# The first edge stage of a graph network: the next step's features scaled out of the transposes' PSUM banks

## The chip, the cores and the metric

The kernel runs on one core of one Trainium2 chip. The metric is the device time of one execution in microseconds (us). Engines go by short names: PE is TensorE, DVE is VectorE, ACT is ScalarE, POOL is GpSimd, SP is SyncE.

## The reference

Two layers of message passing over 50,000 nodes of 160 features (64 scalars and 32 vectors of 3) and 25,000 edges. The change lies in the edge part of the first layer, which computes, with `h` the normalised node features:

```
xj = h[dst];  s, v = xj[:, :64], xj[:, 64:] as (32, 3)
m0 = s @ Wm_ss * dist + (v . r_vec) @ Wm_vv + s @ Lm_s
m1 = (s @ Wm_sv) (x) r_vec + (v @ Wm_vs) * dist + v @ Lm_v
agg = segment_sum([m0, m1], src)
update = bilinear products of h and agg, with the weights Wu_ss, Wu_vv, Wu_sv, Wu_vs
x1 = x + h + update + linear parts
```

(constant factors left out). `dist` and `r_vec` are four numbers of each edge. The update is linear in `agg`, so the kernel computes it edge by edge, with the source's features and the edge's message, and adds the edges' results into the source's row.

## The kernel before, in words

The stages follow one another: weights, nodes, first edges (`stage_edges0`), second edges, nodes again. `stage_edges0` takes 500 edges at a time, four tiles of 125, in 50 steps. Every engine runs the same pipeline: a step works at once on the group before (`o`, its results go out), the group at hand (`c`, its products), the next (`n`, its features and message are made) and the one after (`n2`, its rows are gathered). The order of each engine's work is written out by hand, and semaphores join the engines.

For the next group, PE turns the gathered rows so that edges lie along the free dimension (line 1022, `turn`, in four parts): the source's scalars, the source's vectors, the target's scalars (twice, one copy below the other), the target's vectors. The parts go through a ring of two PSUM banks, `ps_ring`, which out-rows and messages use as well; `ring_bank` says which bank a part has. ACT copies each part to SBUF (line 954) and counts `ring_freed`. The third part goes to `hT_s` (128 rows), the fourth to `hT_v` (96 rows).

DVE then scales (lines 885 to 892): the lower half of `hT_s` by `dist` in place, `hT_v` by `dist` into `far_v`, and `hT_v` by the edge vector `dirs` into `dir_v`. PE's `message` waits for this (`scaled`) and makes the messages out of `hT_s`, `dir_v`, `far_v` and `hT_v`; DVE's lines 896 and 900 work on them.

For the group at hand the bulk of the work is in outer products of 128 x 1000 elements, both inputs in SBUF. Of 16 scalar products POOL makes 4 (line 810) and DVE 12 (line 874); of 12 vector products POOL makes 8 (line 818) and DVE 4 (line 882). PE sums each with two weight tiles (line 1018). Beside these, DVE weighs 16 PSUM banks of PE (line 908, 128 x 1500, one input in PSUM) and PE sums the results (line 1075); line 1064 makes those banks.

In a step DVE runs the 12 scalar products of the group at hand, then the scaling for the next group, then eight blocks of two weighings each, with its four vector products at the head of blocks 0, 2, 4 and 6. POOL issues eight gathers (lines 800, 802), then four times one accumulating DMA (line 833, which adds a tile's results into memory and waits for the landing of the one before) with two vector products behind it, then four scalar products for the next group. PE waits for each product in a fixed order; the first vector product that it sums is POOL's, the second is DVE's first.

Of the kernel before, what the change touches and what calls it, by code (L numbers as in the profile page):

```python
# [27 lines left out]
ALU = mybir.AluOpType  # L28
ACT = mybir.ActivationFunctionType
AX = mybir.AxisListType  # L30
S0, V0, D = 64, 32, 160
VD = 3 * V0
# [524 lines left out]
def stage_edges0(nc, T, W, sem, N, NT, DR):  # L557
# [11 lines left out]
    GE = TPG * P  # L569
# [14 lines left out]
    def ring_at(c, kind, k):  # L584


        if isinstance(c, int):
            s, at = c - LEAD[kind], RING.index((kind, k))
            exists = lambda step, part: 0 <= step + LEAD[part[0]] < NG
            return sum(exists(step, part) for step in range(-2, s) for part in RING) + sum(  # L590
                exists(s, part) for part in RING[:at])
        first = 1 + LEAD[kind]
        return c * len(RING) + (ring_at(first, kind, k) - first * len(RING))

    def ring_bank(c, b, kind, k):

        if isinstance(c, int):
            return ring_at(c, kind, k) % 2
        return ring_at(2 + b, kind, k) % 2
# [9 lines left out]
    with ExitStack() as ctx:  # L609
# [70 lines left out]
        with nc.Block() as block:  # L680
# [180 lines left out]
            @block.vector  # L861
            def _(dve):
                def compare(c, b):
                    dve.wait_ge(rows_loaded, 16 * (c + 1))
                    mine = T["idx"][:, 0, bass.ds(c * TPG, TPG)]
                    nc.vector.tensor_tensor(same[:, :, :], src_rows[0:P, :, :], bcast(mine, 2, P),
                                            ALU.is_equal).then_inc(same_made, 1)

                def pairs_scalar(c, b, q):
                    if OF["D"][0] == q:  # L870
                        dve.wait_ge(scalar_spread, 192 * (c + 1))
                    out = duo_buffer(dve, c, q)
                    k, m = q // 4, q % 4
                    nc.vector.tensor_tensor(out[:, :, :], bcast(x_s[:, k, :], 1, 2), a_s[:, 2 * m:2 * m + 2, :],  # L874
                                            ALU.mult).then_inc(made_d, 1)

                def pairs_vector(c, b, q):
                    if OF["D"][NS["D"]] == len(SS) + q:
                        dve.wait_ge(vector_spread, 288 * (c + 1))
                    out = duo_buffer(dve, c, len(SS) + q)  # L880
                    i, k, m = q // 4, q % 4 // 2, q % 2
                    nc.vector.tensor_tensor(out[:, :, :], bcast(x_v[:, i, k, :], 1, 2), a_v[:, i, 2 * m:2 * m + 2, :],  # L882
                                            ALU.mult).then_inc(made_d, 1)

                def scale(c, b):

                    dve.wait_ge(ring_freed, ring_at(c, "turn", 3) + 1)
                    dve.wait_ge(attr_loaded, 64 * (c + 1))
                    far_s = hT_s[S0:2 * S0, :]
                    nc.vector.tensor_tensor(far_s, far_s, dist[S0:2 * S0, :], ALU.mult)  # L890
                    nc.vector.tensor_tensor(far_v[:, :], hT_v[:, :], dist[0:VD, :], ALU.mult)
                    nc.vector.tensor_tensor(dir_v[:, :], hT_v[:, :], dirs[:, :], ALU.mult).then_inc(scaled, 1)

                def turn_message(c, b):
                    dve.wait_ge(p1_made, c + 1)
                    nc.vector.tensor_tensor(turn_v[:, :], ps_ring[vector_bank(c, b, 0)][0:VD, 0:GE], dirs[:, :], ALU.mult).then_inc(p1_used, 1)

                def add_message(c, b):
                    dve.wait_ge(p2_made, c + 1)
                    nc.vector.tensor_tensor(aT_v[:, :], ps_ring[vector_bank(c, b, 1)][0:VD, 0:GE], turn_v[:, :], ALU.add).then_inc(msg_made, 1)  # L900

                def weigh(c, b, y):

                    dve.wait_ge(y_made, 16 * c + y + 1)
                    wait_for(dve, y_summed, 16 * c + max(0, y - 2), MOST)
                    a, w = y // 2, ps_y[y % 4][:, 0:GE]
                    by = a_v[:, :, a // 2, :] if y % 2 == 0 else x_v[:, :, a // 4, :]
                    nc.vector.tensor_tensor(prod[y % 3][:, :, :], bcast(w, 1, 3), by, ALU.mult).then_inc(y_used, 1)  # L908

                def step(o, c, n, n2):  # L910
                    if o:
                        compare(*o)
                    if c:
                        for q in range(len(SS)):
                            if SS[q] == "D":
                                pairs_scalar(*c, q)
                    if n:
                        scale(*n)
                    for a in range(8):
                        for q in VV_AT.get(a, ()):  # L920
                            if c and VV[q] == "D":
                                pairs_vector(*c, q)
                        if n and a == P1_USED_AT:
                            turn_message(*n)
                        if n and a == ADD_AT:
                            add_message(*n)
                        if c:
                            weigh(*c, 2 * a)
                            weigh(*c, 2 * a + 1)

                nc.vector.memset(zero[:, :], 0.0).then_inc(zeroed, 1)
                pipeline(dve, step)

            @block.scalar
            def _(act):
                def made_in(c, b, kind, k):

                    act.wait_ge(ring_made, ring_at(c, kind, k) + 1)
                    return ps_ring[ring_bank(c, b, kind, k)]

                def order_vec(c, b):

                    act.wait_ge(gathered[b], 64 * (c + 2 - b))
                    nc.scalar.copy(twin[:, :, :, :], bcast(rows[b][:, :, 1, 0:S0], 2, 2))
                    nc.scalar.copy(vec[:, :, :, :].rearrange("p t k (i u) -> p (t k) i u", i=3),
                                   rows[b][:, :, :, S0:D].rearrange("p t k (u i) -> p (t k) i u", i=3)).then_inc(vec_copied, 1)

                def copy_turned(c, b, k):
                    x = made_in(c, b, "turn", k)
                    if k == 0:  # L950

                        wait_for(act, y_made, 16 * (c - 1), MOST)
                    out = (sT[b][0:S0, :], xT_v[:, :], hT_s[:, :], hT_v[:, :])[k]
                    nc.scalar.copy(out, x[0:(S0, VD, 2 * S0, VD)[k], 0:GE]).then_inc(ring_freed, 1)  # L954

                def copy_message(c, b):
                    x = made_in(c, b, "msg", 0)
                    nc.scalar.copy(sT[b][S0:2 * S0, :], x[S0:2 * S0, 0:GE]).then_inc(ring_freed, 1)

                def copy_sums(c, b):  # L960
                    act.wait_ge(duo_summed, (c + 1) * len(BOTH))
                    nc.scalar.copy(sums[:, :], ps_u[:, 0:GE]).then_inc(u_copied, 1)  # L962

                def copy_vector_sums(c, b):
                    act.wait_ge(y_summed, 16 * (c + 1))
                    nc.scalar.copy(uT_v[:, :], ps_r[0:VD, 0:GE]).then_inc(r_copied, 1)

                def copy_out(c, b, k):
                    x = made_in(c, b, "out", k)
                    h = slice(k % 2 * 2, k % 2 * 2 + 2)  # L970
                    if k >= 2:

                        wait_for(act, added, 16 * (TPG * (c - 1) + 2 * (k - 1)), MOST)
                    out = upd[:, h, :] if k < 2 else total[:, h, 0:D]
                    nc.scalar.copy(out, x[0:P, 0:2 * D].rearrange("p (t d) -> p t d", t=2)).then_inc(ring_freed, 1)

                def step(o, c, n, n2):
                    if o:
                        copy_vector_sums(*o)
                    for q in range(len(SS)):  # L980
                        if q in OUT_AFTER and o:
                            copy_out(*o, OUT_AFTER[q])
                        if q == 8 and n:
                            order_vec(*n)
                        if q in TURN_AFTER and n:
                            copy_turned(*n, TURN_AFTER[q])
                    if n:
                        copy_message(*n)
                    if c:
                        copy_sums(*c)  # L990

                act.wait_ge(zeroed, 2)
                pipeline(act, step)
# [834 lines left out]
```

## Time and profile before

| | |
|---|---|
| Median of 3 runs | 5341.33 us (5340.74 to 5355.43) |
| The profiled execution | 5344.5 us, span 5342.7 us |
| Busy over the span | PE 86%, DVE 75%, POOL 69%, ACT 28% |
| First edge stage | from about 500 to about 3880 us of the span |

A row of a timeline has the start in us from the span's start, the length in us, the engine, the line, the operation, its output and inputs, the shapes, and how many neighbours were merged into the row (`x4`); in brackets stands the idle time before it and what ended that. A length counts from the moment an engine takes an instruction up, so a wait for a port or a resource inside it is in the length. PE is the matmul row; matmuls overlap a little.

### The profile page before, as it was taken

What the parts mean: (1) busy time and instruction counts of PE and PEld (TensorE: products, weight loads), DVE (VectorE), ACT (ScalarE), POOL (GpSimd) and SP (SyncE); (2) the same over time, 40 slices, a digit from 0 to 9 for tenths busy, and PEclk for the clock granted to TensorE, in tenths of its full rate; (3) what the DMA queues carried; (4) which work ended last, traced back from release to release, by engine and by line L of the source; (5) the groups of instructions that cost most, each with busy time, mean ns of one, the idle gap of its engine ahead of it and who ended that gap; (6) DMA issues with size and microseconds to landing.
All of it is one profiled execution on the core that took longest, in us unless ns stands there. A gap on an engine that the chain in (4) does not pass through costs nothing. (4 is left out here: it accounts for less than half of the span.)

```text
span 5342.7 us, 76760 instructions
## 1 busy us (share of the span) xinstructions
PE 4620.6 (86%) x23237; PEld 2121.8 (40%) x23237; DVE 4011.4 (75%) x6065; ACT 1522.3 (28%) x3266; POOL 3683.3 (69%) x2051
## 2 busy tenths in 40 slices
PE   4886799999999999999999999999957777776999
PEld 3664222222222222222222222222246766674665
DVE  4886888888888888888888888888834444445887
ACT  4553011111111111111111111111056666654775
POOL 1223777777777777777777777777557777774666
PEclk9777899999999999999999999999967777787999
DMA  6886767677777767776767677777523333336886
GB/s 193 290 291 201 178 171 178 170 177 171 175 172 173 173 173 174 173 173 173 173 173 173 173 173 173 173 173 173 133 57 63 60 61 62 60 47 224 309 309 227
DMA packets 621652, 901.00 MB, mean 169 GB/s; under 512 B 211382, under 2 KB 564897, under 8 KB 621566
## 3 DMA queue, kind: packets, MB, share of 16 engines
q1 hardware_dynamic: 403663, 813.16, 53.9%
q0 software_dynamic: 214400, 85.00, 11.1%
q10 hardware_dynamic: 3503, 1.79, 0.2%
q8 instruction: 42, 0.69, 0.1%
q14 instruction: 44, 0.36, 0.0%
HBM read 656.85 MB, written 241.31 MB: 168 GB/s over the span
## 5 line engine op out<-in xcount | busy, mean ns | idle before, releaser
L818 POOL TENSOR_TENSOR e_duoP<-e_x_v,e_a_v 128x1000 f32<-128x1000 f32 x400 | 1067.4, 3027 | 22.6 <-PE e_ps_u L1018 21.6
L1018 PE MATMUL e_ps_u<-e_duoD,t_w_pair 128*64 128x500 f32 x3200 | 824.1, 616 | 187.8 <-DVE e_duoD L882 184.0
L874 DVE TENSOR_TENSOR e_duoD<-e_x_s,e_a_s 128x1000 f32<-128x1000 f32 x600 | 704.7, 1216 | 163.9 <-PE e_ps_u L1018 155.6
L908 DVE TENSOR_TENSOR e_prod<-e_ps_y,e_a_v 128x1500 f32<-128x1500 f32 x400 | 683.6, 1709 | 92.3 <-PE e_ps_r L1075 88.9
L810 POOL TENSOR_TENSOR e_duoP<-e_x_s,e_a_s 128x1000 f32<-128x1000 f32 x200 | 469.9, 2350 | 406.5 <-PE e_ps_u L1018 348.3
L908 DVE TENSOR_TENSOR e_prod<-e_ps_y,e_x_v 128x1500 f32<-128x1500 f32 x400 | 681.9, 1705 | 0.0
L1018 PE MATMUL e_ps_u<-e_duoP,t_w_pair 128*64 128x500 f32 x2400 | 626.8, 615 | 16.6 <-POOL e_duoP L810 16.3
L833 POOL DMA_INDIRECT x<-e_total,e_put x200 | 459.5, 2298 | 250.3 <-DMA x<-e_total,e_put 123.6
L1064 PE MATMUL e_ps_y<-e_sT,t_w_vec 64*128 64x500 f32 x1600 | 461.4, 666 | 10.6 <-DVE e_prod L908 10.5
L1075 PE MATMUL e_ps_r<-e_prod,t_sum_x 128*32 128x500 f32 x2400 | 448.9, 638 | 8.3 <-DVE e_prod L908 7.4
L882 DVE TENSOR_TENSOR e_duoD<-e_x_v,e_a_v 128x1000 f32<-128x1000 f32 x200 | 442.0, 2210 | 0.0
L1075 PE MATMUL e_ps_r<-e_prod,t_sum_a 128*32 128x500 f32 x2400 | 415.5, 595 | 28.8 <-DVE e_prod L908 28.8
L962 ACT COPY e_sums<-e_ps_u 128x500 f32<-128x500 f32 x50 | 28.8, 576 | 1371.2 <-PE e_ps_u L1018 1371.2
L1018 PEld LDWEIGHTS e_ps_u<-e_duoD,t_w_pair 128*64 128x64 f32 x3200 | 197.0, 138 | 514.7 <-DVE e_duoD L882 260.5
L800 POOL DMA_INDIRECT e_rows<-h,e_ends x200 | 331.1, 1656 | 96.1 <-issue 68.3
L802 POOL DMA_INDIRECT e_rows<-h,e_ends x200 | 351.0, 1755 | 61.0 <-issue 61.0
L890 DVE TENSOR_TENSOR e_hT_s<-e_hT_s,e_dist 64x500 f32<-64x500 f32 x50 | 245.9, 4917 | 174.0 <-ACT e_hT_v L954 174.0
L1269 DVE BATCH_NORM_STATS2 e_stat<-e_x1r 125x6 f32<-125x160 f32 x200 | 50.2, 313 | 434.2 <-DMA e_x1r<-x,e_starts 434.2
L1239 POOL DMA_INDIRECT e_x1r<-x,e_starts x200 | 278.9, 1395 | 93.0 <-POOL e_starts L1236 46.3
L479 POOL TENSOR_TENSOR n_hit<-n_same,t_earlier 125x1000 f32<-125x1000 f32 x50 | 106.7, 2134 | 292.7 <-DVE n_same L431 292.7
L1018 PEld LDWEIGHTS e_ps_u<-e_duoP,t_w_pair 128*64 128x64 f32 x2400 | 129.4, 137 | 443.3 <-issue 251.5
L1517 PE MATMUL e_ps<-e_same,e_mid_s 125*96 125x125 f32 x400 | 114.3, 383 | 207.8 <-DVE e_hid L1309 207.8
(201 smaller groups left out, 8094.6 us busy)
## 6 DMA issues: line engine op xcount, KB each, us to landing
e_a_v<-a_v SPq DMA_DIRECT2D x600, 250.0 KB
e_a_s<-a_s SPq DMA_DIRECT2D x400, 250.0 KB
e_x_v<-x_v SPq DMA_DIRECT2D x300, 250.0 KB
e_x_s<-x_s SPq DMA_DIRECT2D x200, 250.0 KB
n_pre<-agg SPq DMA_DIRECT2D x49, 768.0 KB, 6.7
n_odd<-agg_odd SPq DMA_DIRECT2D x49, 768.0 KB, 7.6
agg<-e_zero SPq DMA_DIRECT2D x200, 187.5 KB
agg_odd<-e_zero SPq DMA_DIRECT2D x200, 187.5 KB
```

Of the source, the lines that this page charges most:

```text
L800: pool.indirect_dma_start(rows[b][:, j, 0, :], None, DR["h0"], bass.IndirectOffsetOnAxis(ends[b][:, 0, j:j + 1], 0)).then_inc(gathered[b], 16)
L802: pool.indirect_dma_start(rows[b][:, j, 1, :], None, DR["h0"], bass.IndirectOffsetOnAxis(ends[b][:, 1, j:j + 1], 0)).then_inc(gathered[b], 16)
L810: nc.gpsimd.tensor_tensor(out[:, :, :], bcast(x_s[:, k, :], 1, 2), a_s[:, 2 * m:2 * m + 2, :], ALU.mult).then_inc(made_p, 1)
L818: nc.gpsimd.tensor_tensor(out[:, :, :], bcast(x_v[:, i, k, :], 1, 2), a_v[:, i, 2 * m:2 * m + 2, :], ALU.mult).then_inc(made_p, 1)
L833: pool.indirect_dma_start(DR["x1"], bass.IndirectOffsetOnAxis(put[:, j:j + 1], 0), total[:, j, :], None, compute_op=ALU.add).then_inc(adde ...
L874: nc.vector.tensor_tensor(out[:, :, :], bcast(x_s[:, k, :], 1, 2), a_s[:, 2 * m:2 * m + 2, :], ALU.mult).then_inc(made_d, 1)
L882: nc.vector.tensor_tensor(out[:, :, :], bcast(x_v[:, i, k, :], 1, 2), a_v[:, i, 2 * m:2 * m + 2, :], ALU.mult).then_inc(made_d, 1)
L908: nc.vector.tensor_tensor(prod[y % 3][:, :, :], bcast(w, 1, 3), by, ALU.mult).then_inc(y_used, 1)
L1018: ins = nc.tensor.matmul(ps_u[half, 0:GE], T["w_pair"][:, first + n, :], x[:, n, :], start=(q == 0), stop=(q == len(BOTH) - 1))
L1064: nc.tensor.matmul(ps_y[y % 4][:, 0:GE], T["w_vec"][part, a, :], sT[b][part, :], start=True, stop=True).then_inc(y_made, 1)
L1075: ins = nc.tensor.matmul(ps_r[32 * i:32 * i + 32, 0:GE], w, prod[y % 3][:, i, :], start=(y == 0), stop=(y == 15))
L1239: pool.indirect_dma_start(x1r[b][:, j, :], None, DR["x1"], bass.IndirectOffsetOnAxis(starts[b][:, j:j + 1], 0)).then_inc(gathered[b], 16)
```

## The change

The three scalings take their features from the PSUM banks of the transposes and no longer from ACT's copies. The first waits for the copy of the third part, the other two for that of the fourth; all still come behind ACT's copies of the same banks. ACT's copy of the third part writes only the upper 64 rows; the copy of the fourth stays as it is.

```diff
                 def scale(c, b):
 
+                    turned_s, turned_v = (ps_ring[ring_bank(c, b, "turn", k)] for k in (2, 3))
+                    dve.wait_ge(attr_loaded, 64 * (c + 1))
+                    dve.wait_ge(ring_freed, ring_at(c, "turn", 2) + 1)
+                    nc.vector.tensor_tensor(hT_s[S0:2 * S0, :], turned_s[S0:2 * S0, 0:GE], dist[S0:2 * S0, :], ALU.mult)
                     dve.wait_ge(ring_freed, ring_at(c, "turn", 3) + 1)
-                    dve.wait_ge(attr_loaded, 64 * (c + 1))
-                    far_s = hT_s[S0:2 * S0, :]
-                    nc.vector.tensor_tensor(far_s, far_s, dist[S0:2 * S0, :], ALU.mult)
-                    nc.vector.tensor_tensor(far_v[:, :], hT_v[:, :], dist[0:VD, :], ALU.mult)
-                    nc.vector.tensor_tensor(dir_v[:, :], hT_v[:, :], dirs[:, :], ALU.mult).then_inc(scaled, 1)
+                    nc.vector.tensor_tensor(far_v[:, :], turned_v[0:VD, 0:GE], dist[0:VD, :], ALU.mult)
+                    nc.vector.tensor_tensor(dir_v[:, :], turned_v[0:VD, 0:GE], dirs[:, :], ALU.mult).then_inc(scaled, 1)
...
-                    out = (sT[b][0:S0, :], xT_v[:, :], hT_s[:, :], hT_v[:, :])[k]
-                    nc.scalar.copy(out, x[0:(S0, VD, 2 * S0, VD)[k], 0:GE]).then_inc(ring_freed, 1)
+                    out = (sT[b][0:S0, :], xT_v[:, :], hT_s[0:S0, :], hT_v[:, :])[k]
+                    nc.scalar.copy(out, x[0:(VD if k % 2 else S0), 0:GE]).then_inc(ring_freed, 1)
```

## Rows read from the trace of the kernel before

**Rows 1.** Busy time of each engine, clock, DMA share, GB/s, by stretch.
```profile
640.93:3767.53 3126.60, 2911.31 (x13632) 853.08 (x13630) 2670.76 (x1786) 348.23 (x611) 2405.67 (x1216) 0.96 0.71 173
```

**Rows 2.** Waits of PE, 700 to 4000 us: total us, times, longest us.
```profile
PE e_ps_u L1018 <- DVE e_duoD L882: 170.3, 49, 3.7
```

**Rows 3.** Timeline of DVE, one step and the start of the next.
```profile
1972.28 5.16 DVE L890 TENSOR_TENSOR e_hT_s<-e_hT_s,e_dist 64x500 f32<-64x500 f32 x1 [3.17 <-ACT e_hT_v L954]
...
1978.63 1.19 DVE L882 TENSOR_TENSOR e_duoD<-e_x_v,e_a_v 128x1000 f32<-128x1000 f32 x1
...
1997.33 4.50 DVE L882 TENSOR_TENSOR e_duoD<-e_x_v,e_a_v 128x1000 f32<-128x1000 f32 x1
...
2038.38 5.17 DVE L890 TENSOR_TENSOR e_hT_s<-e_hT_s,e_dist 64x500 f32<-64x500 f32 x1 [3.17 <-ACT e_hT_v L954]
```

**Rows 4.** Instructions of one line: count, ns shortest/median/longest, first and last start.
```profile
L890 DVE TENSOR_TENSOR e_hT_s<-e_hT_s,e_dist x50: 676/5164/5186, 519.1 to 3767.5; 64x500 f32<-64x500 f32 x50
L908 DVE TENSOR_TENSOR e_prod<-e_ps_y,e_a_v x400: 1698/1706/1722, 582.3 to 3868.4; 128x1500 f32<-128x1500 f32 x134
L896 DVE TENSOR_TENSOR e_turn_v<-e_ps_ring,e_dirs x50: 674/675/675, 526.7 to 3779.9; 96x500 f32<-96x500 f32 x50
```

**Rows 5.** Timeline of POOL, the same step.
```profile
1971.58 5.30 POOL L818 TENSOR_TENSOR e_duoP<-e_x_v,e_a_v 128x1000 f32<-128x1000 f32 x2
1979.04 2.67 POOL L833 DMA_INDIRECT x<-e_total,e_put  x1 [2.15 <-DMA x<-e_total,e_put]
1980.98 5.36 POOL L818 TENSOR_TENSOR e_duoP<-e_x_v,e_a_v 128x1000 f32<-128x1000 f32 x2
...
1994.16 2.00 POOL L833 DMA_INDIRECT x<-e_total,e_put  x1 [0.19 <-issue]
1995.42 5.34 POOL L818 TENSOR_TENSOR e_duoP<-e_x_v,e_a_v 128x1000 f32<-128x1000 f32 x2
```

**Rows 6.** Timeline of DVE and POOL, the second step.
```profile
568.48 12.17 DVE L891 TENSOR_TENSOR e_far_v<-e_hT_v,e_dist 96x500 f32<-96x500 f32 x1
568.83 11.28 POOL L818 TENSOR_TENSOR e_duoP<-e_x_v,e_a_v 128x1000 f32<-128x1000 f32 x5
```

**Rows 7.** Timeline of PE, the step of rows 3.
```profile
1975.17 1.06 PE L1018 MATMUL e_ps_u<-e_duoP,t_w_pair 128*64 128x500 f32 x4
1979.88 1.61 PE L1018 MATMUL e_ps_u<-e_duoD,t_w_pair 128*64 128x500 f32 x4 [3.65 <-DVE e_duoD L882]
...
1985.45 1.00 PE L1045 MATMUL e_ps_ring<-e_hT_s,t_w_msg_s 128*64 128x500 f32 x2
...
1992.90 1.04 PE L1075 MATMUL e_ps_r<-e_prod,t_sum_a 128*32 128x500 f32 x6
...
2005.72 1.11 PE L1064 MATMUL e_ps_y<-e_sT,t_w_vec 64*128 64x500 f32 x4 [0.59 <-DVE e_prod L908]
```

**Rows 8.** Timeline of PE after the last scaling.
```profile
3848.37 1.06 PE L1018 MATMUL e_ps_u<-e_duoD,t_w_pair 128*64 128x500 f32 x4 [1.82 <-DVE e_duoD L882]
```

**Rows 9.** Timeline of POOL and DVE, another step's last run and next scaling.
```profile
2460.55 5.35 POOL L818 TENSOR_TENSOR e_duoP<-e_x_v,e_a_v 128x1000 f32<-128x1000 f32 x2
...
2503.52 5.15 DVE L890 TENSOR_TENSOR e_hT_s<-e_hT_s,e_dist 64x500 f32<-64x500 f32 x1 [3.17 <-ACT e_hT_v L954]
```

**Rows 10.** Timeline of PE and DVE, the last step with a scaling (from 3767.53).
```profile
3771.79 1.06 PE L1018 MATMUL e_ps_u<-e_duoD,t_w_pair 128*64 128x500 f32 x4 [0.20 <-DVE e_duoD L882]
...
3776.98 1.00 PE L1045 MATMUL e_ps_ring<-e_hT_s,t_w_msg_s 128*64 128x500 f32 x2
...
3784.43 1.04 PE L1075 MATMUL e_ps_r<-e_prod,t_sum_a 128*32 128x500 f32 x6
...
3789.23 5.21 DVE L882 TENSOR_TENSOR e_duoD<-e_x_v,e_a_v 128x1000 f32<-128x1000 f32 x1
```

**Rows 11.** Timeline of POOL, a step's second accumulating issue, first and last of 47.
```profile
647.79 2.57 POOL L833 DMA_INDIRECT x<-e_total,e_put  x1 [2.25 <-DMA x<-e_total,e_put]
...
3708.42 2.01 POOL L833 DMA_INDIRECT x<-e_total,e_put  x1 [3.13 <-DMA x<-e_total,e_put]
```

## The prediction

> **What bounds the kernel now.** I read the busy time by stretch first, then what TensorE (PE) waits for, then the timelines of single steps. From the third scaling to the last, 47 steps of the first edge stage take 3126.6 us, 66.52 each, with PE busy 2911 of it at a mean granted clock of 0.96 [rows 1]. PE sets the pace, so what it waits for is what a step can lose. In the list of its waits one row stands out: 49 times, up to 3.7 us, it waits for VectorE's product of line 882, 170 us in all [rows 2].
>
> The timeline of the step that begins at 1972.28 shows why. (Times below are us after this start, where VectorE (DVE) issues line 890.) Line 890 takes 5.16 us there [rows 3], although an unhindered one takes 0.68 [rows 4]. GpSimd (POOL) had started two vector products back to back at -0.70; they end at 4.60 [rows 5], and DVE's instruction ends 0.56 behind them. So a DVE product of two SBUF inputs that comes while POOL multiplies waits, and not for one POOL product but for the whole unbroken run: in the second step line 891 took 12.17 us behind a run of five [rows 6]. DVE's first vector product (line 882) then starts at 6.35, and PE, free at 3.95, stands for 3.65 us until 7.60 [rows 3, 7]. What follows runs at the lower of the two clock levels for a while: the four matmuls behind the stall take 1.61 us, against 1.06 at 2.4 GHz [rows 7, 8].
>
> There is a second place, and it matters more for the sum. DVE's third vector product (line 882 at 25.05) meets POOL's fourth run (23.14 to 28.48) and takes 4.50 us [rows 3, 5]. DVE works on without a break from there, PE waits 0.59 us for it at 33.44 [rows 7], and the next scaling starts 37.62 us after the end of that run [rows 3, 5]. In another step of the same kind the distance is again 37.62: run from 2460.55 to 2465.90, next scaling at 2503.52 [rows 9]. The shortest of the 47 steps, at 66.1 us, are of this kind: DVE and POOL keep them from being shorter, however early PE comes through its first part.
>
> **The change, part by part.** *The three scalings.* Same count, same shapes, but one input now comes from PSUM. Such a product is not held up by POOL: line 908, also PSUM times SBUF, took 1.698 to 1.722 in all 400 of the one kind, spread over all that POOL does in a step, and line 896, of the size in question, 0.674 to 0.675 in all 50 [rows 4]. The bounds for each scaling are 0.67 (line 896) and 5.2 (line 890's maximum, if they were still held [rows 4]); I take the near end, as no product with a PSUM input shows the far one. The first scaling now waits only for the third transposed bank and ends before 0. The other two wait, as now, for the fourth copy and run from 0 to about 1.2 (they are 1.19 apart from the next product today: 5.16 to 6.35 [rows 3]). The copy of the third bank writes 64 rows instead of 128, at the same 500 columns a row: nothing. The banks are held no longer than now: PE's next write into them already waits for the scalings.
>
> *What is late next.* DVE now asks for its first vector product at 1.2 instead of 6.35. It has two SBUF inputs, and POOL's run began at -0.70. So the wait moves on to it: it starts to work when the run ends at 4.60 and ends 1.07 later (POOL run end 28.48, third product's end 29.55 [rows 3, 5]), at 5.67. PE starts at 5.74 instead of 7.60: of 5.2 us taken from the scalings 1.86 arrive. PE's stall falls to about 1.8. One such stall is in this trace, 1.82 us for the same cause, and the four matmuls behind it took 1.06: the clock had stayed up [rows 8].
>
> *The rest of the step.* From PE's start behind the first product to line 1075's fourth sum took 12.64 us in the last step, which runs at the high clock there [rows 10]; from that sum to DVE's third product it is 4.43 (20.62 to 25.05 [rows 3, 7]). So this product is asked for at 5.74 + 12.64 + 4.43 = 22.81, instead of 25.05.
> POOL comes earlier too. Its second run starts 1.26 behind an accumulating DMA issue where nothing holds it (21.88 to 23.14 [rows 5]), but at 6.76 it was held by line 882 and started at 8.70 instead of 8.02. That line is over by then now, so all later runs move up 0.68, if the landing that the issues wait for allows: the fourth to 22.46, ending at 27.80. In the typical step DVE comes 0.35 us too late and waits for the fourth run as before. The last step shows just this: product asked for at 21.70 after its scaling, held 5.21 us [rows 10]. The step then lasts 27.80 + 37.62 = 65.42, which is 1.10 below the mean of 66.52.
> Where DVE comes first, PE alone sets the step: 66.10, less 1.86, less 0.38 of slow clock (5.57 us from line 1018 to line 1045, 5.19 in the last step [rows 7, 10]), less the stall of 0.59: 63.27, a gain of 3.25.
>
> *How often which.* The run's place hangs on the accumulating issue, which waits for a landing: in the 47 steps it comes 5.4 to 7.7 behind the scaling (first 6.86, last 7.74 [rows 11]), median near 6.8, in 12 of them later than 7.1. I estimate 9 steps in which DVE comes first (those 12, less some in which the clock falls all the same and PE is late), and 38 behind the run, at about 1.2, as the early issues are among them.
>
> **Sum.** 38 x 1.2 + 9 x 3.25 = 75 us, and 1 us in the second step, where the first product will wait for the run of five in place of line 891 (end 581.2 instead of 582.4 [rows 6]). The profiled execution's 5344.5 less 76 is 5268.5; the median of the timed runs lies 3.2 below it, so 5266.
>
> **Rivals.**
> *DVE first in most steps.* The margin is 0.35 us of 23. If the issues wait longer, or PE comes through faster, the third product slips in ahead of POOL's fourth run: 47 x 3.25 + 1 = 154, 5187. For it: a quarter of the steps lie there already. Against it: the typical one does not.
> *The fourth run stays.* If the landings and not line 882 set POOL's pace, the run ends at 28.48 as now and no step gets under 66.1: 47 x 0.42 + 1 = 21, 5320. For it: the issues often wait for landings; against it: the stretch between issue and second run is 1.9, elsewhere 1.26 [rows 5].
> *DVE gets between POOL's two products.* Held behind one product only, the first vector product would end before PE is free at 3.95, there would be no stall, and the third would come at 21.0, ahead of the run. PE's steps would last 63.27 - 1.75 = 61.5: 47 x 5.0 + 1 = 236, 5105. Against it stands the run of five [rows 6]. The Trainium skill ("SBUF — State Buffer", Summary: rules for kernel authors) speaks for it: the second of the two to issue blocks fully until the first finishes. By that rule the hold would be one instruction long; the trace disagrees, with holds of two and of five.
> *Slower: the clock falls twice.* Behind the third product PE would stand some 2 us in three pieces within 5 us (it arrives earlier than now, and DVE hardly so). If the clock falls there as well, it costs up to what it costs now: 4% below full, so 8% of the time at half, 5.3 us a step, 2.7 us of work [rows 1]. Less the 0.6 us of slack at 33.44 it is 2.1, against 1.1 gained: 47 us slower, 5388. It decides once more than 1.7 us a step are lost. Against it: the clock stayed up at 1.82 in one piece [rows 8].
> *It does nothing.* If a PSUM input did not free a product from POOL, all stays: 5341. Lines 908 and 896 speak against it [rows 4].
>
> **How the numbers follow.** Forecast 0.62, DVE first 0.18, the run stays 0.08, between the products 0.04, slower 0.04, nothing 0.04. This kernel's measurement tells about 0.3%, 16 us, from no change. Faster takes the forecast, DVE first, between and half of "the run stays": 0.88; the other half and "nothing" 0.08; slower 0.04. The forecast's own span is 5240 to 5293 (all steps behind the run: 47 x 1.0 + 1). The range goes down to "DVE first", 5180, and up short of "the run stays", to 5312.
>
> **What would show it.** Lines 887 to 893 near 0.68 each with no POOL in their way; the first line 882 near 4.5 us; PE's wait for it near 1.8 in place of 3.65; line 882's third near 5 us in most steps and 1.2 in some, steps of 65.4 and 63.3 to match; a granted clock above 0.96. Scalings of 5 us, a first product of 2 us, or all steps of one length would prove me wrong.

## The result and the profile after

The kernel after takes **5302.16 us** (six runs, 5284.16 to 5327.40) against 5341.03 for the kernel before on the same chip: ratio 0.9924, 95% interval 0.9895 to 0.9953, so 39 us faster by the medians (25 to 56 by the interval) where 75 were forecast. The profiled execution (5327.4 us, span 5325.6) is the longest of the six; it is only 17.1 us below the profiled one of before.

In the kernel after, the scalings are lines 890, 892 and 893, and the lines of PE are one higher (1019, 1065, 1076 for 1018, 1064, 1075); in the other kernels below lines are off by up to three, and operation and tiles tell which one is meant. The page's busy time, and then the stretch from the third scaling to the last (columns as in [rows 1]):

```profile
PE 4597.6 (86%) x23237; PEld 2115.3 (40%) x23237; DVE 4092.1 (77%) x6065; ACT 1521.2 (29%) x3266; POOL 3669.7 (69%) x2051
```

```profile
647.90:3751.20 3103.30, 2887.42 (x13632) 845.48 (x13630) 2750.00 (x1786) 347.18 (x612) 2385.96 (x1216) 0.97 0.71 175
```

A product is *asked for* where its row starts and *held* where the row is longer than the 1.19 us that it takes alone; a *run of POOL* is a series of its products without a gap between them.

47 steps now take 66.03 us each (66.52 before). PE is busy 2887.4 us and so stands still for 215.9; before it was 2911.3 and 215.3 [rows 1]. So the change has removed slow clock, 24 us of it, and in sum not one microsecond of waiting. DVE's busy share rose from 75% to 77%, since time in which a product is held counts as busy. The scalings do what they should, yet PE's wait for line 882, in sum shorter than before (135.5 us against 170.3), has become more frequent and its longest longer (first by line, as [rows 4]; then PE's wait, as in [rows 2], where it came 49 times, up to 3.7):

```profile
L890 DVE TENSOR_TENSOR e_hT_s<-e_ps_ring,e_dist x50: 681/681/682, 525.8 to 3749.9; 64x500 f32<-64x500 f32 x50
L893 DVE TENSOR_TENSOR e_dir_v<-e_ps_ring,e_dirs x50: 661/664/665, 527.2 to 3751.9; 96x500 f32<-96x500 f32 x50
L882 DVE TENSOR_TENSOR e_duoD<-e_x_v,e_a_v x200: 1179/2986/11603, 578.2 to 3846.0; 128x1000 f32<-128x1000 f32 x100
```

```profile
PE e_ps_u L1019 <- DVE e_duoD L882: 135.5, 71, 4.4
```

Times below count from the start of line 892 in their step, which lies where the scaling began before. The steps are of three kinds, and DVE's third vector product tells them apart:

| kind | steps | third product asked for | it takes | mean step |
|---|---|---|---|---|
| held by POOL's fourth run | 33 | 22.9 to 25.4 | 4.0 to 6.2 | 65.43 |
| passes | 4 | 22.9 to 23.4 | 1.19 | 63.41 |
| held by three POOL products | 10 | 22.8 to 23.4 | 8.9 to 9.6 | 69.07 |

The third kind was in none of the steps before. One of them, from 1041.55 on (timelines of DVE, POOL and PE of the kernel after):

```profile
1042.73 4.60 DVE L882 TENSOR_TENSOR e_duoD<-e_x_v,e_a_v 128x1000 f32<-128x1000 f32 x1
...
1064.46 9.32 DVE L882 TENSOR_TENSOR e_duoD<-e_x_v,e_a_v 128x1000 f32<-128x1000 f32 x1
...
1063.89 1.99 POOL L833 DMA_INDIRECT x<-e_total,e_put  x1 [0.87 <-issue]
1065.14 5.34 POOL L818 TENSOR_TENSOR e_duoP<-e_x_v,e_a_v 128x1000 f32<-128x1000 f32 x2
1069.71 3.00 POOL L810 TENSOR_TENSOR e_duoP<-e_x_s,e_a_s 128x1000 f32<-128x1000 f32 x1
...
1047.39 1.06 PE L1019 MATMUL e_ps_u<-e_duoD,t_w_pair 128*64 128x500 f32 x4 [1.78 <-DVE e_duoD L882]
...
1073.84 1.93 PE L1019 MATMUL e_ps_u<-e_duoD,t_w_pair 128*64 128x500 f32 x4 [4.21 <-DVE e_duoD L882]
```

The first part is as forecast: first product 4.60, PE's stall 1.78, the matmuls behind it at full clock. Then DVE asks for its third product at 1064.46, 0.68 *ahead* of POOL's fourth run but 0.57 behind the start of the accumulating issue that precedes it, and gets nowhere until 1073.8. For POOL's scalar product (line 810) now follows the run without a gap: PE, some 2 us earlier than before, has already freed its buffer (at about 28.2, ahead of the run's end at 28.9). PE stands for 4.21 us, and what follows runs at the lower clock (1.93). So it is in all ten: PE stands for 3.8 to 4.5 us there, and between 28 and 46 us of the step the granted clock is 0.88 on the mean of the ten, against 1.00 in every other step.

In three of the four steps that pass, DVE asks before that issue begins, in the fourth 0.20 us after its start. One of the three (same views, from 2162.02 on); line 810 follows the fourth run just as closely, but nobody waits for it:

```profile
2184.94 1.19 DVE L882 TENSOR_TENSOR e_duoD<-e_x_v,e_a_v 128x1000 f32<-128x1000 f32 x1
...
2185.36 2.63 POOL L833 DMA_INDIRECT x<-e_total,e_put  x1 [1.57 <-issue]
2187.25 5.37 POOL L818 TENSOR_TENSOR e_duoP<-e_x_v,e_a_v 128x1000 f32<-128x1000 f32 x2
2191.83 5.35 POOL L810 TENSOR_TENSOR e_duoP<-e_x_s,e_a_s 128x1000 f32<-128x1000 f32 x2
```

### The profile page after: what moved, and what is told of

Same layout as the page of the kernel before. It is cut to its first block and busy times, and to the rows that moved or that the text cites. A ratio compares the mean times of both kernels' runs of the same rounds, so it can differ in the third digit from the quotient of the medians.

```text
span 5325.6 us, 76760 instructions
## 1 busy us (share of the span) xinstructions
PE 4597.6 (86%) x23237; PEld 2115.3 (40%) x23237; DVE 4092.1 (77%) x6065; ACT 1521.2 (29%) x3266; POOL 3669.7 (69%) x2051
## 5 line engine op out<-in xcount | busy, mean ns | idle before, releaser
L1019 PE MATMUL e_ps_u<-e_duoD,t_w_pair 128*64 128x500 f32 x3200 | 808.9, 606 | 150.1 <-DVE e_duoD L882 146.2
L810 POOL TENSOR_TENSOR e_duoP<-e_x_s,e_a_s 128x1000 f32<-128x1000 f32 x200 | 489.0, 2450 | 391.6 <-PE e_ps_u L1019 368.5
L882 DVE TENSOR_TENSOR e_duoD<-e_x_v,e_a_v 128x1000 f32<-128x1000 f32 x200 | 743.6, 3718 | 0.0
L833 POOL DMA_INDIRECT x<-e_total,e_put x200 | 432.6, 2163 | 266.0 <-DMA x<-e_total,e_put 112.2
L1065 PE MATMUL e_ps_y<-e_sT,t_w_vec 64*128 64x500 f32 x1600 | 450.5, 652 | 24.4 <-DVE e_prod L909 24.2
L1065 PEld LDWEIGHTS e_ps_y<-e_sT,t_w_vec 64*128 64x128 f32 x1600 | 130.6, 194 | 365.8 <-issue 207.6
```

The lines of the kernel that those rows point to most:

```text
L810: nc.gpsimd.tensor_tensor(out[:, :, :], bcast(x_s[:, k, :], 1, 2), a_s[:, 2 * m:2 * m + 2, :], ALU.mult).then_inc(made_p, 1)
L833: pool.indirect_dma_start(DR["x1"], bass.IndirectOffsetOnAxis(put[:, j:j + 1], 0), total[:, j, :], None, compute_op=ALU.add).then_inc(adde ...
L1019: ins = nc.tensor.matmul(ps_u[half, 0:GE], T["w_pair"][:, first + n, :], x[:, n, :], start=(q == 0), stop=(q == len(BOTH) - 1))
L1065: nc.tensor.matmul(ps_y[y % 4][:, 0:GE], T["w_vec"][part, a, :], sT[b][part, :], start=True, stop=True).then_inc(y_made, 1)
```

## The experiments

The theory after the result: the change works, and the ten long steps eat up half of its gain. Rivals: the change is not what gains at all; DVE's greater share of work is the limit; the clock. Each run is compared with the kernel before on its own chip.

**One scaling back in SBUF.** The edge-vector scaling reads ACT's copy again.

```diff
-nc.vector.tensor_tensor(dir_v[:, :], turned_v[0:VD, 0:GE], dirs[:, :], ALU.mult)
+nc.vector.tensor_tensor(dir_v[:, :], hT_v[:, :], dirs[:, :], ALU.mult)
```

> One of the three scalings, the last (dir_v), takes its input from the copy in SBUF again; the other two stay on PSUM. Theory (a product of two SBUF inputs is held until POOL's unbroken run of vector products ends, one with a PSUM input is not): the last scaling is held from about 0.6 to the end of POOL's first run near 4.7 and takes about 4.6 us, the first vector product follows unhindered in 1.2 us and ends where it ended before the change, PE's wait for it is back at 3.6 us, and the whole is back at about 5341. Rival (the gain comes from the earlier start of the scalings or from two scalings fewer on the shared port): about two thirds of the measured gain stay, about 5315.

Measured: 5284.7 us, ratio 0.9875 (0.9853 to 0.9896). Both missed. The hold does move to this scaling (by line; then PE's timeline, one step):

```profile
L893 DVE TENSOR_TENSOR e_dir_v<-e_hT_v,e_dirs x50: 666/4669/11475, 521.4 to 3717.1; 96x500 f32<-96x500 f32 x50
```

```profile
1562.62 1.06 PE L1019 MATMUL e_ps_u<-e_duoD,t_w_pair 128*64 128x500 f32 x4 [2.37 <-DVE e_duoD L882]
```

but only one scaling and the product stand behind the run's end, not three and the product as before, so PE stalls for 2.37 us and not 3.65; there the expectation was added up wrongly. With a longer first stall this kernel is still no slower than the kernel after: PE and DVE come 0.6 us later to the second place, and one step of 47 is of the long kind instead of ten. That was the first sign that arriving early there is what costs.

**The third product a block earlier**, in the kernel after and, as a control, in the kernel before.

```diff
-for q in VV_AT.get(a, ()):
+for q in {0: (1,), 2: (4,), 3: (7,), 6: (10,)}.get(a, ()):
```

> The changed kernel, and DVE issues its third vector product (of four) one block earlier, ahead of weighings 6 and 7 instead of behind them; the order of PE, POOL and the DMAs is as it was. Theory (what keeps the gain small is the third product, held by POOL's fourth run in 32 of 47 steps, for 4 to 6 us, and in 10 steps for 9 us by that run and a scalar product behind it): asked for near 18.8 it waits for the third run only, until about 21.5, and is done before PE needs it; no step is longer than 64, all lie near 63.3 as the few steps did in which DVE came first, 47 x 3.2 = 150 below before, about 5190. Rival (the gain is small because PE's first stall of 1.8 us remains and the clock falls): the time stays near 5300.

> The kernel before, with the third vector product of DVE one block earlier as in the run beside this one, and the scalings on SBUF as they were. Theory: PE's stall of 3.65 us and the slower clock behind it stay, and they set most steps; only the 0.59 us of wait for DVE late in the step goes, in about a third of the steps: 5 to 20 us below before, 5321 to 5336. If instead the place of the third product is worth as much without the change as with it, about 110 us should go: 5230.

Measured: 5189.31 us, ratio 0.9714 (0.9698 to 0.9730), and 5317.59, ratio 0.9959 (0.9942 to 0.9976). By the ratios the two edits are worth 41 and 22 us alone and 153 together. In the first, steps last 63.1 to 64.9 and the longest wait for a vector product is 1.8 us; in the second the first stall of 3.7 stays and so do steps of 66.09 (PE's wait in the one and in the other):

```profile
PE e_ps_u L1019 <- DVE e_duoD L882: 83.8, 48, 1.8
```

```profile
PE e_ps_u L1018 <- DVE e_duoD L882: 170.4, 47, 3.7
```

The rival falls: the first stall of 1.8 us is still there, and the time is 5189 all the same. So the change frees more than it could bring home: the second place takes it away.

**POOL's accumulating issues behind each pair of products**, not ahead, so that its runs come earlier against DVE's products.

```diff
-if o:
-    targets(*o)
-    scatter(*o, 0)
...
-if o and j in (2, 4, 6):
-    scatter(*o, j // 2)
+if o and j == 2:
+    targets(*o)
+if o and j in (2, 4, 6, 8):
+    scatter(*o, j // 2 - 1)
```

> The changed kernel, and POOL issues each accumulating DMA behind a pair of vector products instead of ahead of it, so that its first run begins behind the gathers, some 3 us earlier against DVE. Theory: the run ends near 1.5 to 3, DVE's first vector product near 2.5 to 4, PE's first wait of 1.8 us shrinks to under 0.5; the later runs move up as well (second about 5.6 to 11, fourth about 20 to 25.5), so the third product, asked for near 21, is held to about 26.5, close to when PE needs it: steps of 62 to 63, about 5341 - 47 x 4 = 5150. If the first run waits for the vector inputs' landing instead, it begins no earlier and the time stays near 5300.

Measured: 5240.01 us, ratio 0.9810 (0.9792 to 0.9828), 90 short of the expectation. In 19 of 47 steps it is now the *fourth* vector product that waits, over 6.5 us each, and these steps last 67.6 against 62.8 of the rest. One of them (DVE, POOL, PE):

```profile
902.97 8.57 DVE L881 TENSOR_TENSOR e_duoD<-e_x_v,e_a_v 128x1000 f32<-128x1000 f32 x1
...
901.66 1.99 POOL L833 DMA_INDIRECT x<-e_total,e_put  x1 [0.19 <-issue]
902.91 7.56 POOL L810 TENSOR_TENSOR e_duoP<-e_x_s,e_a_s 128x1000 f32<-128x1000 f32 x3
...
911.59 1.94 PE L1018 MATMUL e_ps_u<-e_duoD,t_w_pair 128*64 128x500 f32 x4 [5.31 <-DVE e_duoD L881]
```

It is the same mechanism at another place: an issue, then three scalar products in a row.

**POOL's scalar products wait for DVE's third product.** This takes the third POOL product out of the hold and leaves the order of all work as it was.

```diff
+if c:
+    wait_for(pool, made_d, c[0] * len(OF["D"]) + NS["D"] + 3, MOST)
+    waits_alone(pool, T)
```

> The kernel after, with one wait more: POOL starts its first scalar product (line 810) only when DVE's third vector product is done. Theory (ten of the 47 steps last 69.1 us because this product is held behind a run of three, POOL's fourth run and the scalar product that follows it without a gap): the hold ends with the fourth run, near 29.0, so these steps last about 29.0 + 37.6 = 66.6, 2.5 us less; the four that pass ahead of the run stay at 63.4 and the rest near 65.4. Ten times 2.5 makes 25 us: 5302 - 25 = 5277, no hold above 7 us, no step above 67. Rival (the accumulating issue before the run causes the long hold by itself, and it would last as long without the third product): 5302 and the long steps stay, or slower by POOL's wait, 5310.

Measured: 5258.00 us, ratio 0.9851 (0.9826 to 0.9876). The theory holds: no hold above 7.22 us, no step above 67.2, the mean step 65.38 instead of 66.03. In such a step (DVE, POOL) the hold ends with the fourth run, and DVE releases POOL:

```profile
2168.57 7.16 DVE L885 TENSOR_TENSOR e_duoD<-e_x_v,e_a_v 128x1000 f32<-128x1000 f32 x1
...
2168.07 1.99 POOL L833 DMA_INDIRECT x<-e_total,e_put  x1 [1.53 <-issue]
2169.32 5.35 POOL L818 TENSOR_TENSOR e_duoP<-e_x_v,e_a_v 128x1000 f32<-128x1000 f32 x2
2176.13 2.32 POOL L810 TENSOR_TENSOR e_duoP<-e_x_s,e_a_s 128x1000 f32<-128x1000 f32 x1 [1.46 <-DVE e_duoD L885]
```

By the ratios (0.9924 and 0.9851, each with an interval of some 15 us either way) that is 39 us below the kernel after, where 25 were expected; 30 of them are in the 47 steps of the profiled runs. The rival, by which the issue alone makes the long hold, falls.

**More work for DVE**, 0.67 us ahead of weighing 7, into a buffer that nobody reads.

```diff
+extra = sb("e0_extra", [NP, 1, GE])
...
+if y == 7:
+    nc.vector.tensor_tensor(extra[:, :, :], bcast(w, 1, 1), by[:, 0:1, :], ALU.mult)
```

> The kernel after, with an extra DVE product of 0.67 us (a third of a weighing, one input in PSUM, into a buffer that nobody reads) ahead of weighing 7, so that the third vector product is asked for 0.68 later and PE frees POOL's buffer that much later. Theory (the race around POOL's fourth run decides, not DVE's amount of work): the four short steps are lost (4 x 2 = 8 us), of the ten long ones most fall back to the typical length, as line 810 then comes behind a gap (7 x 3 = 21 us gained), the typical ones stay, since their product is held until the run's end anyway: 5302 + 8 - 21 = about 5289. Rival (DVE's work is on the path in every step): 47 x 0.67 = 31 us slower, 5333.

Measured: 5297.42 us, ratio 0.9925 (0.9902 to 0.9948), the same as the kernel after. The rival, 31 us slower, falls: in most steps DVE's time ahead of the third product is covered by POOL's fourth run. But my count missed too. Eleven steps are long. In one of them DVE asks 0.22 *behind* the run's start and is held for 8.44 all the same (DVE, POOL):

```profile
1593.80 8.44 DVE L883 TENSOR_TENSOR e_duoD<-e_x_v,e_a_v 128x1000 f32<-128x1000 f32 x1
...
1593.58 5.36 POOL L819 TENSOR_TENSOR e_duoP<-e_x_v,e_a_v 128x1000 f32<-128x1000 f32 x2
1598.46 2.71 POOL L811 TENSOR_TENSOR e_duoP<-e_x_s,e_a_s 128x1000 f32<-128x1000 f32 x1
```

What makes a step long is therefore not when DVE asks, once it asks too late to pass, but whether the fourth run ends after PE has freed POOL's buffer (near 28.2 where the clock has stayed up): then the scalar product closes up to the run. The traces bear this out without an exception: in the kernel after, the scalar product starts before the run has ended in all ten long steps, and 0.07 to 2.45 us behind its end in all 33 typical ones.

**Another order of the products.** PE sums two of POOL's before DVE's first. All four of DVE's products change their places. Its first weighing now comes ahead of them, and so has to wait itself for the load of the vector inputs (`vector_spread`), which the first product did until now.

```diff
-SS, VV = "PPPPDDDDDDDDDDDD", "PDPPDPPDPPDP"
+SS, VV = "PPPPDDDDDDDDDDDD", "PPDPPDPPDPPD"
...
+if y == 0:
+    dve.wait_ge(vector_spread, 288 * (c + 1))
...
-for q in VV_AT.get(a, ()):
+for q in {1: (2,), 3: (5,), 4: (8,), 7: (11,)}.get(a, ()):
```

> The kernel after with the order of the vector products changed so that PE sums two of POOL's before DVE's first (PPD four times over), DVE's first one a block later, behind two weighings, its third a block ahead of its use. Theory (PE's first stall of 1.8 us is the wait for a product held until POOL's first run ends at 4.6): PE goes on with POOL's second product at about 4.8, stands 0.8 instead of 1.8, the clock stays up, and DVE's first product, asked for at 4.5, ends near 5.8, before it is summed: steps near 61.8 to 62.2, against 63.56 in the run with the third product early, so 47 x 1.5 = 70 below its 5189: 5120. Rival (the wait moves on to another product, as it did in the change itself): 5189 or more.

Measured: 5457.66 us, ratio 1.0225 (1.0197 to 1.0252): slower than the kernel before. A wait did move, to one that the expectation left out. POOL's first run waits for the load of its input (48 times, 184 us in all; DVE's weighings wait for it too, 22 times, 41 us), and PE for POOL (93 times, 142 us), in this step twice (POOL, PE):

```profile
2660.85 4.57 POOL L818 TENSOR_TENSOR e_duoP<-e_x_v,e_a_v 128x1000 f32<-128x1000 f32 x2 [3.78 <-DMA e_a_v<-a_v]
...
2663.20 1.06 PE L1021 MATMUL e_ps_u<-e_duoP,t_w_pair 128*64 128x500 f32 x4 [1.90 <-POOL e_duoP L818]
2665.47 1.88 PE L1021 MATMUL e_ps_u<-e_duoP,t_w_pair 128*64 128x500 f32 x4 [1.22 <-POOL e_duoP L818]
```

Why the load comes so late in this order stays open. As several things change at once here, this run speaks neither for nor against the account of the holds.

**Both moves, and then POOL's scalar products behind DVE's fourth product.** First the issues behind the pairs together with the third product a block earlier; then a wait as above, for the fourth product (`+ 4`).

> POOL's accumulating issues behind each pair of products instead of ahead (as in the run that took 5240), and DVE's third vector product one block earlier (as in the run that took 5189). Theory (both stalls are holds behind POOL's unbroken runs, and PE alone needs about 61.5 us a step): with the first stall and the third product's hold gone, 47 x (66.0 - 61.5) = 212 us below the kernel after, 5090, if the fourth product isn't held long; where it is, as in half the steps of the first of these runs (PE stood 4 to 6 us near 38), 47 x 0.5 x 5 = 118 us of it is lost again, 5208. Rival (the gain of the earlier third product doesn't add to that of the earlier runs): 5240.

> The kernel with POOL's accumulating issues behind its pairs and DVE's third product a block early (it took 5200), with one wait more: POOL starts its first scalar product only when DVE's fourth vector product is done. In that kernel this product was held 7.1 to 8.0 us in 14 of 47 steps, behind POOL's fourth accumulating issue and three scalar products in a row, and those steps last 67 to 70, the others about 62. Theory (the run of three costs it): the 14 steps come down to about 62.5, 14 x 5.5 = 77 us: 5200 - 77 = 5123; POOL's fourth scalar product waits for PE until 46 in any case, so the later start costs nothing. Rival (the wait moves the same work of POOL behind the next gathers, and its next first run comes later than DVE's first product): no gain, 5200 or more.

Measured: 5199.98 us, ratio 0.9751 (0.9710 to 0.9792), and with the wait **5048.62**, ratio 0.9467 (0.9452 to 0.9483). The first has 13 steps (I had counted 14) of 67.8 with the fourth product held over 6.5 us; the rest last 62.3. In the second no fourth product is held that long, and the steps last 60.3 to 62.3, mean 60.71: more than the 77 us expected, since the other steps became shorter as well. Its 47 steps, in the columns of [rows 1], and its fourth product with POOL behind it:

```profile
619.60:3472.88 2853.28, 2789.39 (x13636) 844.92 (x13632) 2637.66 (x1787) 347.45 (x611) 2368.64 (x1216) 1.00 0.76 190
```

```profile
2230.42 1.19 DVE L884 TENSOR_TENSOR e_duoD<-e_x_v,e_a_v 128x1000 f32<-128x1000 f32 x1
...
2231.94 9.19 POOL L810 TENSOR_TENSOR e_duoP<-e_x_s,e_a_s 128x1000 f32<-128x1000 f32 x4 [3.57 <-DVE e_duoD L884]
```

PE stands still for 64 us instead of 216, and its granted clock is 1.00, which takes another 98 us off its busy time. POOL works as much as before (2369 us); only its place has changed.

**The same without the change**: all three edits, the scalings from SBUF.

> The kernel of the run that took 5049 (issues behind the pairs, third product a block early, POOL's scalar products behind DVE's fourth) without the change itself: the three scalings read ACT's copies in SBUF again. Theory (the change takes the hold off the scalings, and how much of it arrives depends on what else is late): POOL's first run ends near 2.66 there, so the first scaling is held until about 3.2, the other two and the first product follow at 4.4, and PE, free at 3.95, starts it at about 5.6 instead of without a wait: 1.7 a step and some slower clock, 47 x 2.1 = 99 us, 5148. Rival (the change is worth what it was worth alone, 39 us): 5088. Second rival (the other edits do it all): 5049.

Measured: 5174.75 us, ratio 0.9672 (0.9649 to 0.9694). Both rivals fall. By the ratios the change, worth 41 us alone, is worth 109 here; its steps are 63.05 us without it and 60.71 with it. The scaling is held, PE stalls, the clock falls (DVE, POOL, PE; one step of 62.4):

```profile
2091.23 3.49 DVE L892 TENSOR_TENSOR e_hT_s<-e_hT_s,e_dist 64x500 f32<-64x500 f32 x1 [3.14 <-ACT e_hT_v L956]
...
2089.61 4.57 POOL L818 TENSOR_TENSOR e_duoP<-e_x_v,e_a_v 128x1000 f32<-128x1000 f32 x2
...
2097.19 1.93 PE L1020 MATMUL e_ps_u<-e_duoD,t_w_pair 128*64 128x500 f32 x4 [2.00 <-DVE e_duoD L884]
```

## Why the prediction was right or wrong

**The scalings**: right. 0.661 to 0.682 in all 150 against 0.67, under whatever POOL did. The Trainium skill says that a VectorE instruction with at most one SBUF input, outside its two-port modes, does not contend with GpSimd ("SBUF — State Buffer", Who interferes with whom); the trace agrees, with 0.682 us as the longest.

**The hold moves on to the first product**: right. 4.60 (forecast 4.5), PE starts at 5.84 (5.74) and stalls for 1.78 (1.8). That the clock stays up behind the stall came true in part. In 39 of the 47 steps the four matmuls behind it take 1.06, as forecast; in the other 8 they take 1.46 to 1.82, the clock falling among them. What I left out is that PE then waits 0.66 more for the first weighing (0.26 or less in those 8). In 24 of the 39 the clock falls behind that second, short wait, with these rows (PE, the step from 1566.24):

```profile
1572.07 1.06 PE L1019 MATMUL e_ps_u<-e_duoD,t_w_pair 128*64 128x500 f32 x4 [1.78 <-DVE e_duoD L882]
1573.79 1.89 PE L1076 MATMUL e_ps_r<-e_prod,t_sum_x 128*32 128x500 f32 x6 [0.66 <-DVE e_prod L909]
1575.61 1.89 PE L1065 MATMUL e_ps_y<-e_sT,t_w_vec 64*128 64x500 f32 x4
```

In the other 15 the group of line 1076 takes 1.04, and the mean granted clock from 5.8 to 12.0 us of the step is 1.00, against 0.59 to 0.77 in the 32. So "the clock stays up" held in 15 steps. The miss cost little: the third product is asked for at 23.6 or later in the 24 instead of near 22.9, and POOL's run holds it as before (65.56 us a step). It even spared them worse: none of the 24 is a long step, and all ten long ones, like the four that pass, are among the other 23, where PE comes earlier.

**The typical step, 65.42**: right. 33 steps have a mean of 65.43.

**"Where DVE comes first, PE alone sets the step", 9 steps at 63.27**: this is the step that failed. The price was right (63.41) and the number was not too high: DVE asks ahead of the fourth run in 14 steps. But only 4 pass. I took the start of POOL's first product for the moment that decides, when a third product that comes more than 0.3 us after the start of the issue, 1.25 us ahead of that, is already held; and I took a hold to be the run of two, when a scalar product could close up to it. Ten steps cost 69.07. The forecast for the 47 steps was 3126.6 - 75 = 3051.6, measured are 3103.3. Of the 51.7 missing, ten long steps make 10 x (69.07 - 65.42) = 36.5 and five fewer passes 5 x (65.42 - 63.27) = 10.8; the last 4 are mostly the gain of 1.2 that I took for 38 steps where the working said 1.1. The run that takes the scalar product out of the hold shows that part of the chain as a cause. That the 36 us by which the median lies above the forecast consist of the same is argued from one profiled execution, the longest of six.

That the median of 5302 lies inside the stated range owes something to luck. It is above the forecast's own span (5240 to 5293); the range went on to 5312 for a rival that did not occur, and two of the six runs lie above even that.

**The rivals.** "DVE first in most steps" had the right place and the wrong condition. The slower rival, a clock that falls again behind the third product, is there in ten steps, with a price of 3.6 each, and not in 47; and it falls there behind one wait of some 4 us from the longer hold, not behind three short ones. "The fourth run stays" is out for the typical step, where it now starts at 22.55 on the mean (forecast 22.46); in the ten long steps it starts at 23.65, later than the 23.10 of before. "Between two POOL products" is out: the hold lasts over two, three and five products. The Trainium skill's rule, by which the second to issue is blocked until the first finishes ("SBUF — State Buffer", Summary: rules for kernel authors), would end the long hold after one instruction; the trace disagrees, with 9.32 us over products of two lines.

The 43 us between the fastest and the slowest run fit a race of some tenths of a microsecond, but only one execution was profiled, so this stays open.

## What to carry to other kernels

When an edit makes one engine earlier, look at every resource that it shares further down the step and ask what it will now meet there, and what it will set free: here an earlier PE let a POOL product close up to a run, and the hold grew from 5 to 9 us. A change that gains little may be half of a larger one: this one was worth 41 us alone and 109 once the products of the two engines were kept apart. Ordering the engine that has slack (POOL waits for DVE before a batch that PE needs late) cost POOL no busy time and brought about half of the largest gain, 152 of 285 us by the ratios.

## What the runs showed of the hardware

- A VectorE product of two SBUF inputs that comes while POOL multiplies is held through POOL's whole run: 4.60 us behind two products, 9.32 behind three. Behind a gap of 0.07 us the next POOL product no longer belonged to the hold (6.24 us in the step from 1697.51 of the kernel after).
- The hold can begin at an accumulating indirect DMA that POOL issues, 1.25 us ahead of the run. In all traces together, DVE's third and fourth products passed all 13 times when asked for up to 0.31 us after the start of such an issue, and were held all 73 times from 0.32 us to 1.24. But the issue alone does not decide: the first and second products passed 53 of 57 times from 0.32 us on, the latest at 0.94. In 44 of these the issue in turn became longer, up to 3.92 us instead of 1.99, as here in the last run, the one without the change (DVE, POOL):

```profile
904.70 1.18 DVE L884 TENSOR_TENSOR e_duoD<-e_x_v,e_a_v 128x1000 f32<-128x1000 f32 x1
...
903.86 3.92 POOL L833 DMA_INDIRECT x<-e_total,e_put  x1 [0.20 <-issue]
```

What makes the difference between these products no run shows.

- POOL's gathers did not hold DVE's scalar products: 5 of them took 5.63 us beside two gathers in the fastest kernel.

```profile
2241.60 5.63 DVE L876 TENSOR_TENSOR e_duoD<-e_x_s,e_a_s 128x1000 f32<-128x1000 f32 x5
...
2242.74 2.29 POOL L800 DMA_INDIRECT e_rows<-h,e_ends  x1 [1.02 <-issue]
2245.33 1.91 POOL L802 DMA_INDIRECT e_rows<-h,e_ends  x1 [0.30 <-issue]
```

- TensorE's clock fell behind short waits: in 8 of the 47 steps among the four matmuls behind a wait of 1.78 us, in 24 behind a second wait of 0.66 us after those four, and in 15 steps with the same two waits it stayed up.
